# A gated delta net with attention and experts on one core: the first norm moved into the loading, four steps for attention's maxima, an output stage by two tiles, and another order of the delta net's steps

## The chip, the core and the metric

The kernel runs on one core of a Trainium2 chip. Its time is the device time of one execution in microseconds (us). Engines: PE is TensorE's matrix unit (PEld its weight loads), DVE VectorE, ACT ScalarE, POOL GpSimd, SP the engine that issues the DMAs (SPq its queue). Each runs its own queue in order, and they wait for each other by semaphores.

## What is computed

Eight batch rows of 512 tokens with 128 features go through a block with adaptive layer norms. Cut to what matters, the reference reads:

```python
mod = (silu(c) @ wmod).reshape(8, 6, 1, 128)      # sa, ca, ga, sb, cb, gb
ga, gb = sign(ga) * max(|ga|, .25), sign(gb) * max(|gb|, .25)
x = x + ga * delta_net(layernorm(x) * (1 + ca) + sa)
x = x + gb * ffn(layernorm(x) * (1 + cb) + sb)

# delta_net: 12 heads, 64 key and 128 value columns
q, k, v = (silu(causal_conv4(h @ W)) for W in (Wq, Wk, Wv))
g, beta = -exp(A_log) * softplus(h @ Wgk + dt_bias), sigmoid(h @ Wb + b_b)
q, k = l2norm(q) * SCALE, l2norm(k)
for t in tokens:
    S = S * exp(g_t)
    S = S + k_t (x) ((v_t - k_t . S) * beta_t)
    o_t = q_t . S
return (rmsnorm(o) * g_norm_weight * silu(h @ Wg)) @ Wo

# ffn: 16 heads of 8 columns, softmax over 512 keys, then the experts
X = X + softmax(q k' / sqrt(8)) v @ wo
X + shared(h2) + sum over the top 2 of 8 experts, weighted
```

## The kernel before

`build` calls `load_weights` and `start_pair(0)` once, each a block of its own that ends in a barrier. Then a loop takes a pair of batch rows in each of four iterations, through four stages with a barrier behind each: `delta_net` (L365), `attention` (L1356), `attention_output` (L1649) and `experts` (L1740). The experts' stage also fetches x of the next pair and makes its first norm, so that only the first pair's is outside the loop.

**Loading.** In `load_weights` (L89) SP issues 23 DMAs (L109 to L127), the weights of the delta net first, c and wmod tenth and eleventh, all counted on one semaphore. PE, DVE and ACT wait for all of them. Then ACT makes silu(c) (L173), PE turns it and multiplies it with wmod (L188), and DVE makes the masks (L205) and the modulation rows, clamped (L210 to L219); in between come copies of three small rows, an exponential of A_log (L177) and the scaling of Wo by the norm's weight (L201). POOL fills the constants meanwhile (to L168). `start_pair` (L223) fetches x in two DMAs (L237), DVE takes mean and variance of both halves (L261 to L266), PE spreads the modulation rows over the partitions (L291, L292) and ACT copies them (L278, L279), DVE scales and shifts (L271 to L273), PE turns (L295) and ACT copies (L282, L285).

**Delta net.** A pair is four units, each half a sequence (4 chunks of 64 tokens of both rows together) of 6 of the 12 heads. For each chunk the recurrence is solved as a triangular system. A unit's steps on PE are twelve convolutions (L561, tap products on DVE L1055), turns of their results (L577), sums over segments of the gates (L568 and L569; the right-hand sides are made on POOL, L1265), the turns of keys and queries (L586), the keys' products (L597), the selection of the system's blocks (L610), and their inversion, which starts with a substitution on POOL and DVE and ends with small products (L643, L653). The chunks' steps come next: the solve (L721), the update of the state (L736, on DVE L1164), the read (L748) and the output (L761), the gate (L705), and on POOL the square (L1330), power (L1333) and product (L1337) of the output's norm, then the turn (L771), the projection by Wo (L780) and the sum with x (L1184, L1185). The residual is DVE L1152. Every engine's queue is merged from several streams of steps. The table `M` gives each kind of step an offset for each of the four units, and a step's place is its unit's or chunk's time plus its offset; nothing else sets the order. PE's results share a ring of two PSUM banks, filled in the order of the same marks.

**The second norm** runs in the delta net's tail in three parts: tiles 0 to 3 (512 columns), 4 to 6 (384) and 7 (128). A part is a first block on DVE (L1224 to L1230, mean and variance), a power on POOL (L1345), a second block on DVE (L1233 to L1239, scale, shift and the sum of squares for attention's own norm), another power on POOL, a product on DVE (L1242), four, three or one turns on PE (L788) and a copy on ACT (L997). The tile's x must have its sum (L1185) before.

**Attention.** q and k are split into three bf16 parts that are laid into slots of 32 columns a head. ACT makes the first (L1560), `parts` (L1398) the other two, on DVE for q of row 0 and on POOL for the rest (L1404 to L1407). PE turns the slots by eights (L1457), ACT copies them (L1570), and DVE copies k of row 0 (L1641). Then come eight groups of four heads of one row. For a group PE makes scores for the maxima (L1473), DVE reduces them, eight reductions of two heads (L1616); `into_queries` splits the negated maxima into three slots of q (L1624 to L1629) and PE turns q again (L1484, copy on ACT L1575), so that the scores (L1497) come out with the maximum taken off. ACT exponentiates (L1600) and PE multiplies with v (L1511). The maxima of the next group run beside the scores of this one.

**Output stage.** PE turns the contexts (L1679), DVE divides by the sums, eight pairs of reciprocal and product (L1722, L1723), PE turns back (L1683), ACT copies by halves (L1703), PE multiplies with wo2 (L1689), DVE adds and makes the norm's squares (L1729 to L1732), POOL the power (L1714), DVE scales (L1736), PE turns (L1695) and ACT copies (L1706). SP fetches the expert weights under it (L1661).

## Time and profile before

| | us |
|---|---|
| median of 3 runs | 3018.16 (3014.08 to 3018.7) |
| profiled execution, its own time | 3006.78 |
| its span | 3005.2 |
| delta-net stage, iteration 1 (first matmul to the next stage's) | 472.7 |
| attention stage | 133.5 |
| output stage | 16.4 |
| experts' stage | 115.9 |
| busy over the span: PE, DVE, ACT, PEld, POOL | 2353.8, 1837.0, 1470.9, 1507.8, 990.3 |
| mean granted clock of TensorE | 0.877 |

A row of a timeline gives the start of an instruction, or of a run of like ones (x24), counted from the start of the span, their time together, engine and line, what is written and read, and in brackets how long the engine had been idle and who released it. Matmuls in fp32 go twice through the array, so that a source instruction can count double there. A row of the windows gives a stretch, its length, busy time and instructions of each engine, the granted clock of TensorE as a share of 2.4 GHz, the mean share of the DMA engines and what they moved. Stages are told apart by their first matmul: L540, L1518, L1679 and L1822. Names of tiles are those of the buffer, so one that shares a bank or was reused can stand under another's name (max_ps, sT_ps).

### The profile page before, as it was taken

To read this page: it belongs to the slowest core of one execution; us is meant where nothing else is said; L and a number is where in the kernel's file an instruction comes from. 1 tells how busy PE (TensorE), PEld (TensorE's weight loads), DVE (VectorE), ACT (ScalarE), POOL (GpSimd) and SP (SyncE) were. 2 spreads that over 40 slices of the span, in tenths; PEclk is the share of its full clock that TensorE was granted. 3 is DMA by queue.
4 is the path that set the end of the run, shared out by engine and by line. 5 is a ranking of instruction groups with operands and counts; after the bars stand their busy time and mean duration, and the time that the engine had idled before them with its cause. 6 is when DMAs were issued, how large, how long until landed. Compare 5 with 4: busy or idle time off the path is not lost. (4 is left out here: it accounts for less than half of the span.)

```text
span 3005.2 us, 72788 instructions
## 1 busy us (share of the span) xinstructions
PE 2353.8 (78%) x30475; PEld 1507.8 (50%) x30475; DVE 1837.0 (61%) x3856; ACT 1470.9 (49%) x2543; POOL 990.3 (33%) x1349
## 2 busy tenths in 40 slices
PE   3787886879678888587957888758895787975888
PEld 1455665326446566523634656642463465664245
DVE  3666655756457665585555767458465566645945
ACT  3556542752455564285245556437324554544832
POOL 1455553100244544400024554440003445543000
PEclk9789898889779888899978898889897889897979
DMA  2000000010000000001000000000100000000010
GB/s 59 2 2 2 3 3 1 1 55 1 9 2 2 2 2 3 1 1 55 1 9 2 2 2 3 3 1 1 55 1 9 2 2 2 3 2 1 1 55 8
DMA packets 35712, 27.63 MB, mean 9 GB/s; under 512 B 5022, under 2 KB 34726, under 8 KB 35366
## 3 DMA queue, kind: packets, MB, share of 16 engines
q1 hardware_dynamic: 35366, 22.75, 2.8%
q8 instruction: 250, 4.10, 0.6%
q14 instruction: 96, 0.79, 0.1%
HBM read 20.65 MB, written 2.10 MB: 8 GB/s over the span
## 5 line engine op out<-in xcount | busy, mean ns | idle before, releaser
L1055 DVE SCALAR_TENSOR_TENSOR conv_acc<-conv_ps,taps,conv_acc 128x506 f32<-128x506 f32 (+2 forms) x576 | 427.6, 744 | 143.7 <-ACT conv_acc L836 132.1
L1616 DVE TENSOR_REDUCE row_max<-max_ps 128x2 f32<-128x1024 f32 x256 | 303.7, 1221 | 45.3 <-PE max_ps L1473 43.5
L1600 ACT ACTIVATE probs<-sT_ps 128x512 f32<-128x512 f32 x512 | 268.5, 612 | 64.5 <-PE sT_ps L1497 64.4
L561 PE MATMUL conv_ps<-hT,w_kqv 128*128 128x512 f32 x384 | 247.3, 730 | 16.2 <-DVE conv_acc L1055 15.5
L1855 ACT ACTIVATE gate_silu<-gate_ps 128x512 f32<-128x512 f32 x144 | 85.7, 598 | 265.6 <-PE up_ps L1794 265.5
L1497 PE MATMUL sT_ps<-q_T,k_T 64*128 64x512 bf16 x512 | 164.4, 416 | 40.3 <-ACT probs L1600 27.9
L1330 POOL TENSOR_TENSOR o_sq<-o_tile 128x768 f32<-128x768 f32 x64 | 93.9, 1467 | 282.1 <-ACT o_tile L979 276.9
L577 PE MATMUL work_ps<-ident,conv_out 128*128 128x128 f32 x768 | 139.6, 313 | 55.7 <-ACT conv_out L853 36.7
L1265 POOL TENSOR_TENSOR seg_rhs<-g,tri 128x512 f32<-128x512 f32 x48 | 50.4, 1049 | 397.2 <-DVE g L1026 241.3
L1282 POOL TENSOR_TENSOR kq_ss<-kq_ss,minus_half 128x16 f32<-128x16 f32 x48 | 139.3, 2902 | 123.4 <-DVE kq_ss L1080 122.6
L836 ACT ACTIVATE conv_acc<-conv_ps,taps 128x512 f32<-128x512 f32 x192 | 132.1, 688 | 92.2 <-PE conv_ps L561 91.2
L1899 DVE TENSOR_TENSOR hidden<-up_ps,gate_silu 128x512 f32<-128x512 f32 x144 | 98.4, 690 | 128.3 <-ACT gate_silu L1855 128.3
L577 PEld LDWEIGHTS work_ps<-ident,conv_out 128*128 128x128 f32 x768 | 104.1, 161 | 140.2 <-issue 75.7
L1333 POOL TENSOR_TENSOR o_var<-o_var,minus_half 128x6 f32<-128x6 f32 x64 | 125.6, 1963 | 123.0 <-DVE o_var L1175 123.0
L1497 PEld LDWEIGHTS sT_ps<-q_T,k_T 64*128 64x128 bf16 x512 | 36.6, 95 | 246.2 <-ACT probs L1600 197.6
L1792 PE MATMUL gate_ps<-h2T,gate_up_w 128*128 128x512 f32 x288 | 155.9, 624 | 0.0
L1803 PEld LDWEIGHTS down_ps<-down_w,hidden 128*128 128x128 f32 x1152 | 139.3, 192 | 32.5 <-issue 32.5
L853 ACT ACTIVATE conv_out<-conv_acc 128x512 f32<-128x512 f32 x192 | 120.8, 629 | 68.7 <-PE work_ps L577 35.1
L1794 PE MATMUL up_ps<-h2T,gate_up_w 128*128 128x512 f32 x288 | 151.5, 608 | 0.0
L1511 PE MATMUL ctx_ps<-probs,v_and_one 128*32 128x512 f32 x1024 | 147.9, 652 | 2.7 <-ACT probs L1600 2.7
L1710 POOL COPY x_ffn<-x 128x1024 f32<-128x1024 f32 x4 | 4.2, 1044 | 436.9 <-POOLq L58 436.9
L705 PE MATMUL us<-wg,h_tiles 128*128 128x384 f32 x256 | 117.4, 588 | 32.7 <-DVE state L1164 32.7
(346 smaller groups left out, 5414.4 us busy)
## 6 DMA issues: line engine op xcount, KB each, us to landing
gate_up_w<-in_L_ffn_e_gate SPq DMA_DIRECT2D x4, 1024.0 KB, 5.6
gate_up_w<-in_L_ffn_e_up SPq DMA_DIRECT2D x4, 1024.0 KB, 7.9
down_w<-in_L_ffn_e_down SPq DMA_DIRECT2D x8, 512.0 KB, 8.7
x<-in_L_attn_hidden_states SPq DMA_DIRECT2D x10, 256.0 KB, 4.1
out<-h_ffn SPq DMA_DIRECT2D x16, 128.0 KB, 2.5
w_kqv<-in_L_attn_Wv SPq DMA_DIRECT2D x1, 768.0 KB
wg<-in_L_attn_Wg SPq DMA_DIRECT2D x1, 768.0 KB
wo<-in_L_attn_Wo SPq DMA_DIRECT2D x1, 768.0 KB
```

Source lines behind the costliest of these rows:

```text
L561: pe.matmul(conv(b), t.w[:, w * 128:(w + 1) * 128], t.hT[:, :, PAD + start:PAD + start + N], start=True, stop=True).then_inc(conv_ps, 1)
L577: m = pe.transpose(o[:, c * 128:(c + 1) * 128], sl[:, b % 2, c, :, :].rearrange("p s t -> p (s t)"), t.ident[:, :])
L836: a.activation(ac[:, b % 2, :, :], conv(b), ACT.Copy, scale=t.taps[:, w, PAD:PAD + 1]).then_inc(conv_init, 1)
L1055: ve.scalar_tensor_tensor(out=ac[:, b % 2, :, d:N], in0=conv(b)[:, :, 0:N - d], scalar=t.taps[:, w, j:j + 1], in1=ac[:, b % 2, :, d:N], op ...
L1282: g_.tensor_tensor(flat, flat, t.mhalf[:, 0:4 * HALF], ALU.pow).then_inc(rs_done, 1)
L1497: pe.matmul(score_bank("score", n)[:, :], t.kT[rows2[r], s, h2, keys * 128:(keys + 1) * 128], t.qT[rows2[r], s, h2, :], start=True, stop=T ...
L1511: last = pe.matmul(cx[32 * j:32 * j + 32, :], t.va[:, s, keys, 4 * g + j, :], pt[:, M % PR, j, :], start=keys == 0, stop=keys == TQ - 1)
L1600: a.activation(pt[:, M % PR, e, :], score_bank("score", n)[:, :], ACT.Exp).then_inc(exp_ok, 1)
L1616: v.tensor_reduce(mx[:, s, q, h:h + 2], mb[u % 2][:, :, :], AX, ALU.max).then_inc(max_ok, 1)
L1792: pe.matmul(gp[k % 3][:, :], t.wgu[:, e, 0, f * 128:(f + 1) * 128], t.h2T[:, b * 512:(b + 1) * 512], start=True, stop=True)
L1794: pe.matmul(up[k % 3][:, :], t.wgu[:, e, 1, f * 128:(f + 1) * 128], t.h2T[:, b * 512:(b + 1) * 512], start=True, stop=True).then_inc(gu_ps, 1)
L1803: m = pe.matmul(bank("down", n)[:, c * 128:(c + 1) * 128], hid[:, n % 2, f, c * 128:(c + 1) * 128], t.wdn[:, e, f, :], start=f == 0, stop= ...
```

## The change

Four things. In the loading, one function `load_and_start` replaces the two: c, wmod and x are loaded first and each group of loads has its own semaphore; DVE, PE and ACT wait for what they use; the norm of the first pair runs in the same block, Wo's scaling comes last, and one barrier is gone.

```diff
+            sp.dma_start(crow[:, :], src["L0_c"]).then_inc(mod_in, 16)
+            sp.dma_start(wmod[:, :], src["L0_wmod"]).then_inc(mod_in, 16)
+            for s in range(2):
+                sp.dma_start(t.x[s * CK:(s + 1) * CK, :, :],
+                             src["L0_attn_hidden_states"][s:s + 1, :, :].rearrange("a (c t) d -> t (a c) d", t=CK)).then_inc(x_in, 16)
+            for name, at in (("L0_attn_dt_bias", 0), ("L0_attn_b_b", NH), ("L0_attn_A_log", 2 * NH)):
+                sp.dma_start(row[:, at:at + NH], src[name].rearrange("(a c) -> a c", a=1)).then_inc(rows_in, 16)
+            sp.dma_start(t.wgb[:, 0:NH], src["L0_attn_Wgk"]).then_inc(loaded, 16)
+            sp.dma_start(t.wgb[:, NH:2 * NH], src["L0_attn_Wb"]).then_inc(loaded, 16)
+            sp.dma_start(gnw[:, :], src["L0_attn_g_norm_weight"].rearrange("(p a) -> p a", a=1)).then_inc(scale_in, 16)
+            sp.dma_start(t.wo[:, :, :], src["L0_attn_Wo"].rearrange("(h p) d -> p h d", p=DV)).then_inc(scale_in, 16)
...
-        NLOAD = 16 * 23
+            sp.wait_ge(loaded, 16 * 16)
...
                 m = pe.matmul(misc_ps[0:B, 2 + c, 0:384], cT[:, :], wmod[:, c * 384:(c + 1) * 384], start=True, stop=True)
             m.then_inc(mod_ps, 1)
+            pe.wait_ge(rows_in, 48)
+            pe.matmul(misc_ps[:, 0, 0:3 * NH], t.ones[0:1, :], row[:, :], start=True, stop=True).then_inc(row_done, 1)
+            pe.wait_ge(sel_ok, 1)
+            pe.wait_ge(mod_rows, 1)
+            pe.matmul(ps[:, 0, :], sel[:, :], t.mod[:, 0:512], start=True, stop=True)
+            pe.matmul(ps[:, 1, 0:256], sel[:, :], t.mod[:, 512:768], start=True, stop=True).then_inc(mod_ok, 1)
...
             v.wait_ge(consts, 2)
-            v.wait_ge(row_done, 1)
-            link(v.tensor_copy(t.hrow[:, :], misc_ps[:, 0, 0:2 * NH]))
-            v.tensor_copy(t.nA[:, :], misc_ps[:, 0, 2 * NH:3 * NH]).then_inc(a_log, 1)
-            v.wait_ge(nA_done, 1)
-            link(v.tensor_scalar(t.nA[:, :], t.nA[:, :], -1.0, None, ALU.mult))
-            link(v.tensor_scalar(t.wo[:, :, :].rearrange("p h d -> p (h d)"), t.wo[:, :, :].rearrange("p h d -> p (h d)"),
-                                 gnw[:, 0:1], None, ALU.mult))
             link(v.tensor_copy(t.identb[:, :], t.ident[:, :]))
...
+                centred(b)
+            v.wait_ge(row_done, 1)
+            link(v.tensor_copy(t.hrow[:, :], misc_ps[:, 0, 0:2 * NH]))
+            v.tensor_copy(t.nA[:, :], misc_ps[:, 0, 2 * NH:3 * NH]).then_inc(a_log, 1)
             v.wait_ge(modbc, 2)
```

In attention the constant in k's slots is -1.0 instead of 1.0, so the maxima are stored as they are: `into_queries` has four steps instead of six, the last of which subtracts straight into the slot. `parts` merges its last two steps the same way. The groups are now described by a list with a table of places, `SPREAD`; for groups of four heads the order from the second phase on is the same as before. In the first phase k of row 0 is turned first, in all four banks, then q; ACT copies k's first two and q's last three, DVE k's last two and q's first; the first maxima wait for three of DVE's and two of ACT's copies.

```diff
-        link(eng.tensor_tensor(groups(r), groups(r), mid, ALU.subtract))
-        return eng.tensor_copy(*spread(r, s, w, 2))
+        return eng.tensor_tensor(e[:, :, (Q_EIGHTS, K_EIGHTS)[w][2].start, :], groups(r), mid, ALU.subtract)
 
     def turn_bank(n):
-        return tb[n % 4 if n < 2 * TQ else n % 2]
+        return tb[n if n < TQ else n % 2]
...
-            for n in range(2 * TQ):
+            for n in range(TQ + 2):
                 turned(n)
-            pe.wait_ge(tr_ok, TQ)
-            pe.wait_ge(k0_ok, TQ)
-            for u in range(EACH):
+            pe.wait_ge(tr_ok, 2)
+            pe.wait_ge(k0_ok, 3)
+            maxima(0)
+            maxima(1)
+            turned(TQ + 2)
+            pe.wait_ge(tr_ok, 3)
+            maxima(2)
+            turned(TQ + 3)
+            maxima(3)
+            for u in range(TQ, FIRST[1]):
+                if u % 2 == 0:
+                    pe.wait_ge(tr_ok, 2 + u // 2)
                 maxima(u)
-                turned(2 * TQ + u)
-            maxima(EACH)
-            maxima(EACH + 1)
+                for n in range(2):
+                    turned(2 * TQ + 2 * (u - TQ) + n)
...
-                v.wait_ge(max_ok, EACH * (i + 1))
-                mlink(v.tensor_scalar(m, m, -1.0, None, ALU.mult))
+                m, rest = mx[:, s, :, hs], mr[:, :, 0:n]
+                v.wait_ge(max_ok, FIRST[i + 1])
                 mlink(v.tensor_copy(q[:, :, :, MAX_AT], m))
-                mlink(v.tensor_tensor(mr[:, :, :], m, q[:, :, :, MAX_AT], ALU.subtract))
-                mlink(v.tensor_copy(q[:, :, :, MAX_AT + 1], mr[:, :, :]))
-                mlink(v.tensor_tensor(mr[:, :, :], mr[:, :, :], q[:, :, :, MAX_AT + 1], ALU.subtract))
-                v.tensor_copy(q[:, :, :, MAX_AT + 2], mr[:, :, :]).then_inc(neg_ok, 1)
+                mlink(v.tensor_tensor(rest, m, q[:, :, :, MAX_AT], ALU.subtract))
+                mlink(v.tensor_copy(q[:, :, :, MAX_AT + 1], rest))
+                v.tensor_tensor(q[:, :, :, MAX_AT + 2], rest, q[:, :, :, MAX_AT + 1], ALU.subtract).then_inc(neg_ok, 1)
...
-                        v.memset(t.kx[:, s, :, MAX_AT:MAX_AT + 3], 1.0).then_inc(blank, 1)
+                        v.memset(t.kx[:, s, :, MAX_AT:MAX_AT + 3], -1.0).then_inc(blank, 1)
             parts(v, link, 0, 0, re[:, 0, :]).then_inc(q0_ok, 1)
-            for q in range(TQ):
-                v.wait_ge(tr_ps, 2 * q + 2)
-                v.tensor_copy(t.kT[:, 0, :, q * 128:(q + 1) * 128], turn_bank(2 * q + 1)).then_inc(k0_ok, 1)
+            for n, o in ((2, t.kT[:, 0, :, 256:384]), (3, t.kT[:, 0, :, 384:512]), (TQ, t.qT[:, 0, :, 0:128])):
+                v.wait_ge(tr_ps, n + 1)
+                v.tensor_copy(o, turn_bank(n)).then_inc(k0_ok, 1)
```

In the output stage the pairs of reciprocal and product work on two tiles at once, and the product with wo2 waits for each half's copy.

```diff
-            pe.wait_ge(cT_ok, 2)
             for c in range(TILES):
+                pe.wait_ge(cT_ok, c // 4 + 1)
                 m = pe.matmul(ps[:, 6 + c // 4, (c % 4) * 128:(c % 4 + 1) * 128], cT[:, c, :], t.wo2[:, :],
                               start=True, stop=True)
                 if c % 4 == 3:
...
+            for k in range(TILES // 2):
+                v.wait_ge(cx_ps, k + 1)
+                cs = slice(2 * k, 2 * k + 2)
+                z = ps[:, 2 * (k % 2):2 * (k % 2) + 2, :].rearrange("p c (h z) -> p c h z", h=AH)
+                link(v.reciprocal(rc[:, cs, :], z[:, :, :, AD]))
+                v.tensor_tensor(cn[:, cs, :, :], z[:, :, :, 0:AD], bc(rc[:, cs, :].unsqueeze(3), 128, 2, AH, AD),
```

In the delta net only the table `M` is another; P, LAG and all steps are the same. Two of its lines:

```diff
-    state_mm=(-10.0942, -18.0644, -52.3917, -89.4457), solve_mm=(0.7155, 0.6048, 0.6116, 8.2453),
+    state_mm=(-50.786, -30.1357, -41.9704, -139.5488), solve_mm=(0.6999, 1.0789, 1.4448, 9.2421),
...
-    sec_pow0=(9.8062, 49.5514, -28.2304, 0), sec_c=(-2.4822, 19.4157, 13.9789, 0),
+    sec_pow0=(-4.2263, 19.7608, -26.3038, 0), sec_c=(2.715, -1.5277, 10.8027, 0),
```

What the table moves is shown by the orders of the instructions. Lines of the delta net stand 14 lower in the changed kernel (L1345 is now L1331). First POOL at the end of the delta net (o_sq, o_var, o_tile: the norm of a chunk's output; inverse_work: the second norm's powers), before:

```order
L1345 TENSOR_TENSOR inverse_work<-inverse_work,minus_half 128x4
L1330 TENSOR_TENSOR o_sq<-o_tile 128x768
L1333 TENSOR_TENSOR o_var<-o_var,minus_half 128x6
L1337 TENSOR_TENSOR o_tile<-o_tile,o_var 128x768
L1330 TENSOR_TENSOR o_sq<-o_tile 128x768
L1333 TENSOR_TENSOR o_var<-o_var,minus_half 128x6
L1337 TENSOR_TENSOR o_tile<-o_tile,o_var 128x768
L1345 TENSOR_TENSOR inverse_work<-inverse_work,minus_half 128x4
L1345 TENSOR_TENSOR inverse_work<-inverse_work,minus_half 128x3 x2
L1345 TENSOR_TENSOR inverse_work<-inverse_work,minus_half 128x1 x2
```

and now:

```order
L1331 TENSOR_TENSOR inverse_work<-inverse_work,minus_half 128x4
L1316 TENSOR_TENSOR o_sq<-o_tile 128x768
L1319 TENSOR_TENSOR o_var<-o_var,minus_half 128x6
L1323 TENSOR_TENSOR o_tile<-o_tile,o_var 128x768
L1331 TENSOR_TENSOR inverse_work<-inverse_work,minus_half 128x4
L1316 TENSOR_TENSOR o_sq<-o_tile 128x768
L1319 TENSOR_TENSOR o_var<-o_var,minus_half 128x6
L1323 TENSOR_TENSOR o_tile<-o_tile,o_var 128x768
L1331 TENSOR_TENSOR inverse_work<-inverse_work,minus_half 128x3 x2
L1331 TENSOR_TENSOR inverse_work<-inverse_work,minus_half 128x1 x2
```

The power of part 1's second block (128x4, the second of the two) has moved ahead of the last chunk's square, power and product. Next DVE in the same place, behind the residual of the last chunk but one, before:

```order
L1152 SCALAR_TENSOR_TENSOR v<-ks,neg_Gam,v 128x128 x6
L1233 TENSOR_TENSOR h_ffn<-h_ffn,inverse_work 128x512
L1234 TENSOR_TENSOR h_ffn<-h_ffn,mod_rows 128x512
L1235 TENSOR_TENSOR h_ffn<-h_ffn,mod_rows 128x512
L1237 TENSOR_TENSOR inverse_work<-h_ffn 128x512
L1238 TENSOR_REDUCE inverse_work<-inverse_work 128x4
L1239 TENSOR_SCALAR inverse_work<-inverse_work 128x4
L1184 TENSOR_TENSOR o_sq<-work_ps,mod_rows 128x128
L1185 TENSOR_TENSOR x<-x,o_sq 128x128
```

and now, behind the last chunk's:

```order
L1138 SCALAR_TENSOR_TENSOR v<-ks,neg_Gam,v 128x128 x6
L1219 TENSOR_TENSOR h_ffn<-h_ffn,inverse_work 128x512
L1220 TENSOR_TENSOR h_ffn<-h_ffn,mod_rows 128x512
L1221 TENSOR_TENSOR h_ffn<-h_ffn,mod_rows 128x512
L1223 TENSOR_TENSOR inverse_work<-h_ffn 128x512
L1224 TENSOR_REDUCE inverse_work<-inverse_work 128x4
L1225 TENSOR_SCALAR inverse_work<-inverse_work 128x4
L1170 TENSOR_TENSOR o_sq<-work_ps,mod_rows 128x128
L1171 TENSOR_TENSOR x<-x,o_sq 128x128
```

Part 1's second block (L1233 to L1239, now L1219 to L1225) is issued one chunk later. Further on, around the last chunk's sum, before:

```order
L1185 TENSOR_TENSOR x<-x,o_sq 128x128
L1233 TENSOR_TENSOR h_ffn<-h_ffn,inverse_work 128x384
L1234 TENSOR_TENSOR h_ffn<-h_ffn,mod_rows 128x384
L1235 TENSOR_TENSOR h_ffn<-h_ffn,mod_rows 128x384
L1237 TENSOR_TENSOR inverse_work<-h_ffn 128x384
L1238 TENSOR_REDUCE inverse_work<-inverse_work 128x3
L1239 TENSOR_SCALAR inverse_work<-inverse_work 128x3
L1242 TENSOR_TENSOR inverse_work<-h_ffn,inverse_work 128x384
L1224 TENSOR_REDUCE inverse_work<-x 128x1
```

and now:

```order
L1223 TENSOR_TENSOR inverse_work<-h_ffn 128x384
L1224 TENSOR_REDUCE inverse_work<-inverse_work 128x3
L1225 TENSOR_SCALAR inverse_work<-inverse_work 128x3
L1170 TENSOR_TENSOR o_sq<-work_ps,mod_rows 128x128
L1171 TENSOR_TENSOR x<-x,o_sq 128x128
L1228 TENSOR_TENSOR inverse_work<-h_ffn,inverse_work 128x384
L1210 TENSOR_REDUCE inverse_work<-x 128x1
L1211 TENSOR_SCALAR inverse_work<-inverse_work 128x1
```

The last chunk's sum (L1184, L1185, now L1170, L1171) has gone behind part 2's second block. Then PE, where unit 0's first solve (L721, now L707) meets unit 1's segment sums (L568, now L554) and key products (L597, now L583), before:

```order
L568 MATMUL work_ps<-seg_rhs,later 128x512
L569 MATMUL work_ps<-neg_mask,ident_bf 128x512
L577 MATMUL work_ps<-ident,conv_out 128x128 x4
L653 MATMUL work_ps<-inverse_work 32x32 x48
L561 MATMUL conv_ps<-hT,w_kqv 128x512
L586 MATMUL work_ps<-ident,keys_work 128x128 x8
L577 MATMUL work_ps<-ident,conv_out 128x128 x4
L597 MATMUL work_ps<-kq_T 64x128 x16
L721 MATMUL us<-v,inverse_T 64x128 x12
L736 MATMUL us<-v,k_end 64x128 x12
L761 MATMUL ks<-v,qk 64x128 x12
L561 MATMUL conv_ps<-hT,w_kqv 128x512
```

and now:

```order
L563 MATMUL work_ps<-ident,conv_out 128x128 x4
L554 MATMUL work_ps<-seg_rhs,later 128x512
L555 MATMUL work_ps<-neg_mask,ident_bf 128x512
L554 MATMUL work_ps<-seg_rhs,later 128x512
L555 MATMUL work_ps<-neg_mask,ident_bf 128x512
L554 MATMUL work_ps<-seg_rhs,later 128x512
L555 MATMUL work_ps<-neg_mask,ident_bf 128x512
L707 MATMUL us<-v,inverse_T 64x128 x12
L722 MATMUL us<-v,k_end 64x128 x12
L747 MATMUL ks<-v,qk 64x128 x12
L547 MATMUL conv_ps<-hT,w_kqv 128x512
L583 MATMUL work_ps<-kq_T 64x128 x16
```

The segment sums have moved behind unit 0's small products, and the key products behind solve, update, output and a convolution. At unit 1's first solve it is the solve that has moved, behind the three segment sums and the key products; at unit 2's it has moved behind a projection (L780) and the third segment sum.

## Rows read from the trace of the kernel before

**Rows 1.** Windows: start and end, length, busy us and instructions per engine, clock, DMA share

```profile
48.90:521.60 472.70, 362.22 (x6339) 262.66 (x6339) 288.49 (x645) 237.44 (x417) 224.22 (x309) 0.87 0.01 2
521.60:655.10 133.50, 110.83 (x752) 38.91 (x753) 95.02 (x126) 100.34 (x167) 15.32 (x13) 0.89 0.00 1
655.10:671.50 16.40, 9.18 (x64) 7.71 (x65) 9.39 (x26) 2.57 (x4) 3.69 (x4) 0.85 0.75 217
...
787.40:1261.50 474.10, 365.61 (x6338) 265.54 (x6338) 288.56 (x645) 237.41 (x417) 224.42 (x308) 0.85 0.01 2
```

**Rows 2.** Timeline of the loading and the first norm, all engines: start, us, instruction, idle before

```profile
8.95 0.26 POOL L168 MEMSET g_masked<- 128x192 f32 x1
...
18.08 0.31 ACT L173 ACTIVATE c_silu<-c_row 8x128 f32<-8x128 f32 x1 [15.98 <-DMA norm_w<-in_L_ffn_norm_w]
...
19.07 2.73 PE L188 MATMUL misc_ps<-wmod_sb,c_silu_T 128*8 128x384 f32 x4 [0.27 <-ACT c_silu_T L175]
...
22.10 1.80 DVE L205 TENSOR_SCALAR neg_mask<-tri 128x64 bf16<-128x64 f32 x8
...
29.64 0.21 DVE L252 COPY sel<-pick 8x128 f32<-8x128 f32 x1 [0.99 <-PEq L58]
...
34.70 0.69 DVE L261 TENSOR_REDUCE ln_st<-x 128x4 f32<-128x512 f32 x1 [4.85 <-DMA x<-in_L_attn_hidden_states]
...
48.92 3.58 PE L540 MATMUL ks<-wgk_wb,h_tiles 128*128 128x24 f32 x16 [2.50 <-PEq L58]
```

**Rows 3.** Timeline of attention's first phase, iteration 1, PE, POOL and ACT

```profile
532.69 0.61 PE L1457 MATMUL sT_ps<-ident_bf,q_slots 128*128 128x128 bf16 x8 [3.08 <-DVE q_slots L1407]
...
544.38 0.61 POOL L1407 CAST k_slots<-qk_rest 128x512 bf16<-128x512 f32 x1
...
552.00 1.02 ACT L1575 ACTIVATE q_T<-sT_ps 128x1024 bf16<-128x1024 bf16 x1 [2.53 <-PE sT_ps L1484]
```

**Rows 4.** Timeline between two groups of heads, iteration 1, DVE and PE

```profile
577.13 0.18 DVE L1624 TENSOR_SCALAR row_max<-row_max 128x16 f32<-128x16 f32 x1
...
590.37 0.62 PE L1484 MATMUL sT_ps<-ident_bf,q_slots 128*128 128x128 bf16 x8 [0.31 <-DVE q_slots L1629]
```

**Rows 5.** Timeline of the output stage, iteration 1, DVE, PE and ACT

```profile
659.51 0.29 DVE L1723 TENSOR_TENSOR ctx_n<-ps_c,rec_sum 128x128 f32<-128x128 f32 x1
...
660.88 2.05 PE L1689 MATMUL ps_c<-wo_ffn,ctx_nT 128*128 128x128 f32 x16 [0.69 <-ACT ctx_nT L1703]
...
670.05 0.69 ACT L1706 ACTIVATE h2T<-ps_c,norm_w 128x512 f32<-128x512 f32 x1 [0.91 <-PE ps_c L1695]
```

**Rows 6.** Windows: one microsecond near the end of the output stage, iteration 1

```profile
668.00:669.00 1.00, 0.52 (x3) 0.12 (x3) 0.69 (x1) 0.55 (x1) 0.11 (x1) 0.50 0.02 6
```

**Rows 7.** Timeline of the delta net's tail, iteration 1, DVE and POOL

```profile
495.57 0.29 DVE L1184 TENSOR_TENSOR o_sq<-work_ps,mod_rows 128x128 f32<-128x128 f32 x1 [4.73 <-PE work_ps L780]
...
497.98 1.47 POOL L1330 TENSOR_TENSOR o_sq<-o_tile 128x768 f32<-128x768 f32 x1 [5.97 <-ACT o_tile L979]
...
504.19 1.01 POOL L1345 TENSOR_TENSOR inverse_work<-inverse_work,minus_half 128x4 f32<-128x4 f32 x1
...
505.23 0.69 DVE L1242 TENSOR_TENSOR inverse_work<-h_ffn,inverse_work 128x512 f32<-128x512 f32 x1 [3.73 <-POOL inverse_work L1345]
...
509.37 0.29 DVE L1184 TENSOR_TENSOR o_sq<-work_ps,mod_rows 128x128 f32<-128x128 f32 x1 [0.81 <-PE work_ps L780]
...
514.47 0.28 DVE L1224 TENSOR_REDUCE inverse_work<-x 128x1 f32<-128x128 f32 x1
```

**Rows 8.** Timeline of PE around unit 0's first solve, iteration 1

```profile
165.84 1.38 PE L597 MATMUL work_ps<-kq_T 64*64 64x128 f32 x26 [0.16 <-ACT kq_T L906]
...
167.34 1.52 PE L721 MATMUL us<-v,inverse_T 64*64 64x128 f32 x21
...
171.56 1.13 PE L561 MATMUL conv_ps<-hT,w_kqv 128*128 128x512 f32 x2
```

**Rows 9.** Windows: PE at one level of its clock, iteration 1

```profile
146.00:164.00 18.00, 14.81 (x161) 8.07 (x156) 3.05 (x8) 10.75 (x18) 7.61 (x24) 0.50 0.01 2
```

410 lines of the change are left out of this document (193 added, 217 removed).

## The prediction

> **What bounds the kernel now.** I read the windows by stage first [rows 1]. A delta-net stage takes 472.70 us, in which PE, the busiest engine, works 362.22; attention takes 133.50 with PE 110.83, DVE 95.02 and ACT 100.34; the output stage takes 16.40 with PE 9.18 and DVE 9.39. No engine fills its stage, so what counts is which wait ends last at each hand-over. The timelines of the hand-overs that the change touches came next: the loading [rows 2], attention's first phase [rows 3], the step from one group of heads to the next [rows 4], the output stage [rows 5, 6] and the delta net's tail and a piece of its middle [rows 7, 8]. The kernel runs its four iterations one after the other, each behind a barrier, so a microsecond saved on the last chain of a stage counts four times, and one in the loading once.
>
> **The loading, once.** Before, nothing starts until the last of 23 loads has landed, at 18.08 [rows 2]. DVE then makes the masks (eight operations from 22.10, 1.80 us) and the modulation rows (16 operations, from 23.90 to 28.65: the copy at 29.64 had been idle for 0.99). Only then, in a second block, x is fetched; it has landed at 34.70, is normalised, shifted and turned, and the delta net's first matmul is at 48.92, 14.2 later, a barrier included. Now c and wmod are the first two loads and x the next two. What gates the start is POOL, whose last constant is written at 8.95+0.26 = 9.2. From ScalarE's silu to the end of the product with wmod it takes 18.08 to 21.80 = 3.7, with room for the masks on DVE beside it. So the product is ready at about 12.8 and the rows, 4.75 long, at 17.5. Behind them come the same 14.2 from the mean of x to the first matmul, DVE's late copies of the head's rows (three small ones, 0.7) and 1.3 of waiting that I estimate, since ScalarE's spread of the rows stands behind the exponential of A_log and its table load. That makes 33.7 instead of 48.9: **-15.2**. The loads are no cover that fails: even with x's whole wait of 4.85 on top of 18.1 all has landed at 23, ahead of the first user. Bounds -12 (the product with wmod held up by loads) and -17 (no waiting behind the exponential).
>
> **Attention's first phase.** PE's first turn waits 3.08 us, for q's third part, which DVE makes [rows 3]; k's come from POOL, which gets its input earlier. Now k's four turns go first and use the wait, the first maxima need three of the eight copies less, and each split loses a step, on POOL the L1407 of 0.61. What then comes last is the second row's k: POOL ends its fourth step at 544.99 (544.38+0.61); with 0.6 less per split and an input that ScalarE hands over about a microsecond earlier I get 543.2. From there two turns, a pair of maxima, its reduction, four short steps and the turn back, together 5.4, lead to the copy that ends at 549.6 instead of 553.02 [rows 3]: **-3.4**. Bounds -1.5 (only POOL's own shortening counts) and -5 (all of PE's wait and the steps).
>
> **Four steps for the maxima.** A step is 0.18 long [rows 4], so two fewer free at least 0.36 of DVE a group. But PE waits for the last of them only 0.31 (the turn at 590.37); with that gone its own queue of scores and values comes last and covers the rest. So 0.31 for each of 7 groups, **-2.2**. Bounds -1.5 and -3; without the cover of PE's queue it would be the latter. Both edits together: -5.6 an iteration, **-22.4** for four.
>
> **The output stage.** The last of eight pairs of reciprocal and product ends at 659.80 [rows 5]. Four wider pairs save overheads, but PE's turns feed them, and the first waits for its second tile: I take 0.3, one short operation. The product with wo2 waits 0.69 at 660.88, for the second copy of ScalarE; its first half will wait for the first alone, so 0.6 of this goes. **-0.9** an iteration, -3.6 in all; bounds 0 and -1.3. The expert weights move under this stage. At 668 to 669 the DMA engines' share is 0.02 [rows 6], and the last copy ends at 670.05+0.69 = 670.7 [rows 5]: 2.7 us of margin, so they don't take over.
>
> **The delta net's tail.** DVE waits 3.73 us at 505.23 for POOL's power at 504.19, which stands on POOL's queue behind the last chunk's square (497.98), power and norm [rows 7]. Parts 2 and 3 of the second norm hang behind that wait: part 2's second block comes only after the last chunk's sum (509.37, which follows from PE's projection and stays), and part 3 starts at 514.47. In the new order part 1's second block (six operations, five of 0.69 as the one at 505.23: 3.9 us) is issued behind the last residual and fills the 4.73 us in which DVE idles ahead of 495.57; its power goes ahead of the last chunk's square on POOL, which idles 5.97 us there. So the product at 505.23 and part 2's first block come 3.73 earlier, the first part's wait is gone, and part 2's second block and its power lie ahead of the last chunk's sum instead of behind it. Of the 5.10 us from that sum to part 3 the sum itself (0.6) and part 2's product (under 0.5) remain: part 3 starts at 510.4. **-4.0** an iteration, -16. What is late next is the last chunk's own chain, which nothing here shortens: bound -4.5 (part 3 right behind the sum at 510.0). The other bound is 0.
>
> **The delta net's middle.** No instruction is added or removed; the rows of all four engines come in another order. At unit 0's first solve [rows 8] small products of the next unit's keys (1.38) go ahead of the solve (1.52), update, output and a convolution, which ends at 172.69. Afterwards the solve is about 1 us earlier and the products about 4 later. At unit 1's and unit 2's it is the other way round: the solve goes behind key products or a projection and segment sums. Such swaps cancel unless one of them lies on a chain, and the rows don't show which does; PE's sum is the same. I take **-1** an iteration, -4, near the middle of the bounds -8 and +6: about half of the 5.35 us from 167.34 to 172.69 for each of the three hand-overs between units, to either side.
>
> **Sum.** -15.2 - 22.4 - 3.6 - 16.0 - 4.0 = -61.2 us. The profiled execution took 3006.78 us (span 3005.2), 0.38% less than the median of the runs, 3018.16; the terms don't depend on that, so I take them off the median: **2957 us**. All lower ends together (-17, -32, -5.2, -18, -32) give -104, all upper ones (-12, -12, 0, 0, +24) nothing.
>
> The granted clock was 0.50, that is 1.2 GHz, from 146 to 164 us [rows 9], in which PE worked 14.81 of 18.00, and 0.87 over the stage; the second delta-net stage had 0.85, and PE 3.4 us more work in a stage 1.4 longer [rows 1]. My sum leaves the clock as it is.
> The Trainium skill, TensorE: Matmul & The Clock Gate (Part 1: The HAM clock gate), states that the throttled state is the default and that activity releases it, idleness brings it back. This case's rows agree only in part: in the stretch at 0.50 PE was busy for 82% of the time. By that rule shorter pauses would pay twice; that is the rival "clock" below.
>
> **The rivals.**
> *Slower: what is moved back.* At each of three hand-overs something goes behind other work: unit 1's key products behind solve, update, output and a convolution (167.34 to 172.69, 5.35 us [rows 8]), then the solves of units 1 and 2 behind products and segment sums. If the chain of what is deferred ends last each time, 3 hand-overs in 4 iterations lose as much: +64, with the other terms -57.2: 3025. It decides from 57.2/12 = 4.8 us a hand-over. For it: PE idles 110 us a stage [rows 1], so chains through several engines come last. Against: at the place shown PE hardly waits for the products' input (0.16 at 165.84), and what goes back in one chain goes forward in the other. 4%.
> *The tail keeps its length.* The new place on DVE holds up the sums or the state of the last chunks, or the power still comes late: 2973. For it: DVE's queue is in order and the block now stands between the last residual and the last chunk's variance. Against: the idle time ahead of 495.57. 11%.
> *Attention's first phase keeps its length*, bound by ScalarE's thirteen copies and splits: 2957 + 13.6 = 2971. 5%.
> *The middle closes gaps.* Of 110 us of PE's idle time in a stage 7 go: -28 instead of -4, 2933. For it: the gaps are there; against: no row shows one whose releaser comes earlier by this. 18%.
> *The clock.* The mean granted clock of the delta-net stage rises by 0.03. From 0.85 to 0.87 PE had 3.4 us less work; 0.03 makes 5 a stage, -20: 2937. 7%. That it falls by as much gives 2977, which the range holds as well.
>
> **Numbers.** My forecast, 2957, has 55%. The range 2920 to 2990 takes in all rivals but the slower one, and the bounds of the terms short of all their ends at once. About 0.2%, 6 us, is what a measurement of this kernel can tell from no change. Slower by more: the first rival, 4%. Within it: the first rival at about 5 us a hand-over, or three terms at their upper ends, 2%. Faster: 94%.
>
> **What would show it.** Right: the first delta-net matmul near 33.7; the first copy of turned-back queries ends some 28.0 after the stage's first matmul (31.4 before), and an attention stage near 128; the output stage 15.5; DVE's wait for POOL's power in the tail gone and the last part's first reduction 4 us nearer to the last chunk's projection; a delta-net stage of 467 to 469. Wrong: a delta-net stage outside 460 to 475 means the middle's order mattered; a tail whose longest wait is again one for POOL's power; a start above 38; a granted clock more than 0.02 away from 0.87.

## The result, and the profile after

The changed kernel takes 2885.72 us (median of four runs, 2877.64 to 2900.73) against 3016.12 (3009.76 to 3018.7) for the kernel before: ratio 0.9577, 95% interval 0.9542 to 0.9611. That is 130 us less; the forecast was 61 less, 2957, with a range of 2920 to 2990, and the result lies below it. Its profiled execution took 2877.64 us with a span of 2875.9; the granted clock was 0.894 over the span. Split at the first matmuls of each stage, sums over the four iterations, us:

| | before | after | difference | forecast |
|---|---|---|---|---|
| until the first delta-net matmul | 48.9 | 32.9 | -16.0 | -15.2 |
| delta net | 1899.0 | 1826.0 | -73.0 | -20.0 |
| attention | 530.4 | 489.6 | -40.8 | -22.4 |
| output | 67.1 | 67.1 | 0.0 | -3.6 |
| experts | 459.7 | 460.3 | +0.6 | 0 |

The windows of the stages after, iteration 1, and the second delta-net stage (columns as in [rows 1]):

```profile
32.92:487.46 454.54, 349.63 (x6332) 254.97 (x6339) 288.28 (x645) 237.43 (x417) 223.62 (x309) 0.88 0.01 2
487.46:609.62 122.16, 105.71 (x752) 39.03 (x753) 90.05 (x108) 101.01 (x168) 13.02 (x11) 0.93 0.00 1
609.62:627.20 17.58, 10.29 (x65) 8.90 (x65) 8.79 (x18) 2.57 (x4) 3.66 (x4) 0.79 0.70 201
743.80:1196.60 452.80, 348.61 (x6332) 253.42 (x6338) 288.15 (x645) 236.03 (x416) 223.64 (x309) 0.88 0.01 2
```

In the delta net DVE, ACT and POOL work as long as before; PE works 12.6 us less in a stage (362.22 before) for the same instructions. The part of the stage in which PE is idle fell from 110.5 to 104.9 us. So the 18 us of this stage are mostly PE's own busy time, a thing the prediction's sum left alone.

**The loading**, timeline after:

```profile
9.81 2.73 PE L214 MATMUL misc_ps<-wmod_sb,c_silu_T 128*8 128x384 f32 x4 [0.27 <-ACT c_silu_T L193]
12.57 0.28 DVE L254 COPY mod<-misc_ps 8x128 f32<-8x128 f32 x1 [1.01 <-PE misc_ps L214]
17.22 0.67 DVE L237 TENSOR_REDUCE ln_st<-x 128x4 f32<-128x512 f32 x1
24.96 0.69 DVE L276 TENSOR_TENSOR cen<-cen,ln_st 128x512 f32<-128x512 f32 x1 [1.04 <-ACT mod_rows L198]
32.92 0.38 PE L526 MATMUL ks<-wgk_wb,h_tiles 128*128 128x24 f32 x1 [2.59 <-PEq L58]
```

The product with wmod is ready at 12.57 (forecast 12.8), the rows at 17.2 (17.5), x waits for nobody (no wait ahead of L237, 4.85 in [rows 2]), the wait behind ACT's spread of the rows is 1.04 (my estimate was 1.3), and the first matmul is at 32.92 (33.7).

**Attention's first phase and the step between groups**, timeline after; the copy of the queries that were turned back ends at 515.15, 27.69 after the stage's start, and was 31.42 before:

```profile
502.79 1.15 POOL L1397 TENSOR_TENSOR q_slots<-qk_rest,q_slots 128x512 bf16<-128x512 f32 x1
...
507.77 1.16 POOL L1397 TENSOR_TENSOR k_slots<-qk_rest,k_slots 128x512 bf16<-128x512 f32 x1
...
514.13 1.02 ACT L1569 ACTIVATE q_T<-sT_ps 128x1024 bf16<-128x1024 bf16 x1
...
536.79 0.21 DVE L1621 CAST q_slots<-row_max 128x16 bf16<-128x16 f32 x1
...
537.80 0.62 PE L1471 MATMUL sT_ps<-ident_bf,q_slots 128*128 128x128 bf16 x8
```

The turn at 537.80 no longer waits for DVE (0.31 in [rows 4]), as forecast. Once the groups run evenly, it takes 11.46 us from one to the next instead of 11.84.

**The output stage**, first the turns of the contexts before, then the same stage after:

```profile
655.13 3.69 PE L1679 MATMUL ps_c<-ident,ctx 128*128 128x128 f32 x32 [1.84 <-PEq L58]
```

```profile
609.62 5.51 PE L1674 MATMUL ps_c<-ident,ctx 128*128 128x128 f32 x32 [1.49 <-PEq L58]
...
616.04 0.44 PE L1679 MATMUL ps_c<-ident,ctx_n 128*128 128x128 f32 x2 [0.26 <-DVE ctx_n L1720]
616.32 2.01 PE L1685 MATMUL ps_c<-wo_ffn,ctx_nT 128*128 128x128 f32 x16
```

The wait of 0.69 ahead of the product with wo2 is gone, as forecast. But the same 32 turns took 5.51 us instead of 3.69, since the stage began at the lower level of the clock (0.79 over the stage, 0.85 before): that took back what the edit gave.

**The delta net's tail**, POOL and DVE after:

```profile
464.53 1.01 POOL L1331 TENSOR_TENSOR inverse_work<-inverse_work,minus_half 128x4 f32<-128x4 f32 x1 [3.73 <-DVE inverse_work L1225]
466.77 1.47 POOL L1316 TENSOR_TENSOR o_sq<-o_tile 128x768 f32<-128x768 f32 x1 [1.23 <-ACT o_tile L965]
```

```profile
478.81 0.28 DVE L1170 TENSOR_TENSOR o_sq<-work_ps,mod_rows 128x128 f32<-128x128 f32 x1
479.86 0.56 DVE L1228 TENSOR_TENSOR inverse_work<-h_ffn,inverse_work 128x384 f32<-128x384 f32 x1 [0.44 <-POOL inverse_work L1331]
480.34 0.28 DVE L1210 TENSOR_REDUCE inverse_work<-x 128x1 f32<-128x128 f32 x1
```

The first part's power runs ahead of the last chunk's square, DVE's wait of 3.73 at the product is gone (the 3.73 above is POOL's own, ahead of the power), and part 3 starts 1.53 behind the last sum (480.34 less 478.81) instead of 5.10 [rows 7]. From that sum to the next stage's first matmul it is 8.65 us instead of 12.23, 3.6 less. But the sum itself comes later: it now follows part 2's second block on DVE without a pause, where it had waited 0.81 for PE [rows 7], and it starts 12.04 us behind the last chunk's square (466.77) instead of 11.39. From that square to the next stage it is 20.69 us instead of 23.62: the tail gives -2.9, forecast -4.0.

### The profile page after: what moved, and what is told of

The parts are those of the page before. It is cut to its first block and busy times, and to the rows that moved or that the text cites. A ratio compares the mean times of both kernels' runs of the same rounds, so it can differ in the third digit from the quotient of the medians.

```text
span 2875.9 us, 72634 instructions
## 1 busy us (share of the span) xinstructions
PE 2284.8 (79%) x30451; PEld 1476.8 (51%) x30475; DVE 1812.7 (63%) x3752; ACT 1473.7 (51%) x2547; POOL 977.4 (34%) x1337
## 5 line engine op out<-in xcount | busy, mean ns | idle before, releaser
L547 PE MATMUL conv_ps<-hT,w_kqv 128*128 128x512 f32 x384 | 253.9, 748 | 4.4 <-DVE conv_acc L1041 3.9
L1483 PE MATMUL sT_ps<-q_T,k_T 64*128 64x512 bf16 x512 | 156.6, 392 | 42.9 <-ACT probs L1598 30.3
L1498 PE MATMUL ctx_ps<-probs,v_and_one 128*32 128x512 f32 x1024 | 139.9, 619 | 2.7 <-ACT probs L1598 2.7
L1150 DVE SCALAR_TENSOR_TENSOR state<-state,gam_all,us 128x128 f32<-128x128 f32 x336 | 91.6, 341 | 76.2 <-PE ks L747 76.0
```

The source lines that it names most:

```text
L547: pe.matmul(conv(b), t.w[:, w * 128:(w + 1) * 128], t.hT[:, :, PAD + start:PAD + start + N], start=True, stop=True).then_inc(conv_ps, 1)
L1483: pe.matmul(score_bank("score", n)[:, :], t.kT[rows2[h % 2], s, h // 2, keys * 128:(keys + 1) * 128], t.qT[rows2[h % 2], s, h // 2, :], st ...
L1498: last = pe.matmul(cx[p:p + 32, :], t.va[:, s, keys, h + j, :], pt[:, M % PR, j, :], start=keys == 0, stop=keys == TQ - 1)
```

## The experiments

The profile alone can't say how much of -73 is the tail and how much the middle, nor which of two edits shortened attention's first phase. "Before" in a ratio is the kernel before on the same chip.

### Each part alone

**a_start**: before with `load_and_start`. 

> The kernel before with load_and_start alone. Step theory (the sum of the path): the first delta-net matmul moves from 48.9 to about 33 us and the rest keeps its length, so -16 us, 3000, ratio 0.9947. Rival (what starts earlier changes the clock of the stages behind): more than 25 us either way from 3016. In both the stages have the lengths of before.


Measured 2988.47, 0.9917 (0.989 to 0.9944), which is -25 us (-33 to -17); first delta-net matmul at 32.9. The term stands by the profile; the ratio shows some us more, and no run says where from.

**b_four**: before with the new `into_queries` and `parts`, in the old first phase. 

> The kernel before with the four steps of into_queries and the shorter split alone; attention's first phase keeps its old order. Step theory: a group of heads takes 11.5 us instead of 11.84 in the steady part (-0.38 each, -2.7 an iteration) and the first phase loses about 1.5, so -4 an iteration, -17 in all, 2999. Rival, the clock: the shorter waits also take away the stretches at 1.2 GHz in the second and third group and in the last one, then -8 an iteration, -32, 2984.


Measured 2988.25, 0.9917 (0.9887 to 0.9947), -25 us, between the two theories. Its four attention stages take 499.5 us, against 530.4 before and 489.6 in the changed kernel.

**b_first**: before with the new order of the first phase, but with the six steps and the longer split. 

> The kernel before with the new order of attention's first phase alone (k turned first, fewer copies waited for), six steps and the long split. Step theory: the turned-back copy of the first group starts about 2 us earlier, nothing else moves: -2 an iteration, -8 in all, 3008. Rival, the clock: PE works closer together in the phase, the stretches at 1.2 GHz in the next two groups go, -5 an iteration, -20, 2996.


Measured 3013.25, 0.9987 (0.9964 to 1.001), -11 to +3 us: not told from none, nor from the 8 us of the first theory; the clock's 20 are excluded.

**d_order**: before with the new table `M`. 

> The kernel before with the new table M alone. By the changed kernel's delta-net stages: 457 us instead of 475 a stage, -73 in all, 2943, ratio 0.976; 3.5 of the 18 a stage lie in the tail behind the last chunk's output, the other 14 ahead of it. Rival (a part of the stage's gain came with the earlier start or with attention's new order): a stage above 465, over 2975. Attention and output keep the lengths of before if the clock of a stage depends on its own work; if not, they move by over 2 us a stage.


Measured 2946.88, 0.9781 (0.9749 to 0.9813), -66 us where tail and middle together were forecast at -20. Its stages have 1843.8 us of delta net, and the windows of two of them read:

```profile
48.77:507.56 458.79, 352.88 (x6339) 257.16 (x6339) 288.21 (x645) 237.72 (x417) 223.27 (x309) 0.88 0.01 2
...
2226.56:2681.92 455.36, 347.91 (x6338) 254.54 (x6339) 288.06 (x645) 237.08 (x417) 223.21 (x309) 0.88 0.01 2
```

By the two profiles (1899.0 before) it is -55. The profiled execution of before was one with short stages: six kernels with the old table (before, a_start, b_four, b_first and, below, b_split and c_output) have 1910 us of delta net on average, which makes it -66, as the ratio has it. The ratios of the four parts give -25, -25, -4 and -66 us, and the next one -4, together -124 against the whole change's -128, so the parts add up and the miss has its seat mainly in the table.

**c_output**: before with the new output stage alone. 

> The kernel before with the output stage by two tiles alone. My forecast was -0.9 an iteration, -3.6 in all; the changed kernel's stages read 16.0 where the clock is as before and 17.5 where it is lower, so I now expect -0.4 an iteration, 16.0 instead of 16.4, and nothing that the total can show. Rival (the stage waits for the expert weights): 16.4 with PE's or DVE's waits moved only.


Measured 3003.64, 0.9987 (0.9962 to 1.0013). Two of its output stages:

```profile
661.41:679.82 18.41, 11.82 (x65) 10.61 (x65) 8.78 (x18) 2.57 (x4) 3.65 (x4) 0.69 0.67 193
1406.46:1422.16 15.70, 8.66 (x64) 7.30 (x65) 8.78 (x18) 2.57 (x4) 3.65 (x4) 0.88 0.77 226
```

At 0.88 the stage takes 15.70; the old one took 16.38 both at 0.85 (before) and at 0.88 (a_start): -0.7, near the forecast's -0.9. At 0.69 it takes 18.41, 2.7 more. The edit's gain is real and smaller than the step between the clock's levels.

### Tail against middle

**d_tail**: the old table with the new tail alone, three numbers of `M`; PE's and ACT's orders stay.

```diff
-    sec_pow0=(9.8062, 49.5514, -28.2304, 0), sec_c=(-2.4822, 19.4157, 13.9789, 0),
+    sec_pow0=(9.8062, 49.5514, -28.2304, 0), sec_c=(1.0, 2.0, 13.9789, 0),
-    sec_d=(-42.1104, -59.9818, -40.358, 0), sec_pow1=(19.4239, -16.316, 3.8034, 0),
+    sec_d=(-42.1104, -59.9818, -40.358, 0), sec_pow1=(11.0, -16.316, 3.8034, 0),
```

> The kernel before with three numbers of M changed (sec_c of parts 1 and 2, sec_pow1 of part 1), so that DVE's and POOL's rows of the second norm stand in the tail as in the changed kernel, and PE's, ACT's and all rows ahead of the tail stay. Order theory: the time from the last chunk's output to attention falls by 3.5 us a stage, -14 in all, 3002, ratio 0.9954, and PE's idle time in a stage by as much (from 110 to 107). Rival (the tail is worth nothing without the new order ahead of it): no change.


Measured 3000.08, 0.9973 (0.995 to 0.9997): -8, with an interval of -15 to -1; the forecast's -16 lies just outside, the 4 times 2.9 of the chain inside. From the last chunk's square to the next stage it takes 20.7 us in each of its four stages (23.6 before), and PE's wait ahead of the last turns (L788) fell from 8.6 to 5.9 us a stage.

**d_mid**: the new table with the old tail (`sec_c` -0.5 and 5.0, `sec_pow1` 3.0). 

> The kernel before with the new table, but those three numbers set so that the second norm's rows stand as before: the new order of the middle without the new tail. Order theory: the delta-net stage is 3.5 us longer than with the whole table, -69 + 14 = -55, 2961, ratio 0.982. Of the 14 us a stage some 2 are idle time of PE that is gone and some 12 are PE's own work, the same instructions, that reads shorter since more of it ran at 2.4 GHz. Rival (middle and tail only pay together): above 2975.


Measured 2948.19, 0.981 (0.9777 to 0.9843): -57 us from the middle alone, 14 a stage, where I had 1. By its profile a stage is 12.8 us shorter than before, on average of the four: 2.9 less of PE's idle time and 9.9 less of its busy time.

### What the middle's gain is made of

PE's lines before and in d_order, stage 1 (columns: line, shapes, count, then busy us and mean ns, then idle before it and for whom):

```profile
L561 PE MATMUL conv_ps<-hT,w_kqv 128*128 128x512 f32 x96 | 62.9, 744 | 4.5 <-DVE conv_acc L1055 4.5
...
L721 PE MATMUL us<-v,inverse_T 64*64 64x128 f32 x384 | 26.4, 282 | 8.2 <-ACT gate L966 8.2
...
L568 PE MATMUL work_ps<-seg_rhs,later 128*128 128x512 f32 x24 | 17.5, 819 | 8.3 <-POOL seg_rhs L1265 5.1 <-ACT decay L893 2.4 <-ACT inverse_work L945 0.8
```

```profile
L561 PE MATMUL conv_ps<-hT,w_kqv 128*128 128x512 f32 x96 | 62.4, 737 | 1.8 <-DVE conv_acc L1055 1.7
...
L721 PE MATMUL us<-v,inverse_T 64*64 64x128 f32 x384 | 27.1, 289 | 4.1 <-ACT gate L966 4.1
...
L568 PE MATMUL work_ps<-seg_rhs,later 128*128 128x512 f32 x24 | 14.9, 708 | 6.2 <-POOL seg_rhs L1265 4.7 <-ACT decay L893 1.1 <-ACT inverse_T L954 0.4
```

Waits shrink in three places (2.7 for DVE's tap products, 4.1 at the solves, 2.1 at the segment sums) and grow at the turns (L577, 12.2 to 17.0) and elsewhere. The other part is busy time: the same 24 segment sums take 819 ns each before and 708 after. On average of the four stages PE's idle time is 111.0 us before and 105.5 in d_order (2.9 of that is the tail), its busy time 363.7 and 355.4.

The busy time is a matter of the clock. Averages of a stage, us, from the stages' windows and the stretches in which the trace has the clock at 1.2 GHz; in the first two rows, of the six kernels with the old table named above, and of the changed kernel, d_order and old_first (below):

| | stage | PE idle | PE busy | at 1.2 GHz | PE busy in that | busy, less half of that |
|---|---|---|---|---|---|---|
| old table | 477.5 | 109.8 | 367.7 | 148 | 119.6 | 307.9 |
| new table | 457.8 | 104.5 | 353.3 | 120 | 92.2 | 307.2 |
| before | 474.8 | 111.0 | 363.7 | 138 | 110.0 | 308.7 |
| d_order | 460.9 | 105.5 | 355.4 | 125 | 96.8 | 307.0 |
| warm_b (below) | 484.7 | 91.4 | 393.3 | 125 | 105.5 | 340.5 |

At 1.2 GHz a matmul takes nearly twice as long (eight of L1511, before: 1.93 us at 646.67 and 1.07 at 650.15), so the last column estimates what PE would be busy at the full clock throughout. It is the same for both tables within 1 us. Of the 20 us between the tables 5 are idle time and 14 are busy time, and nearly all of those 14 are matmuls that ran at 2.4 GHz and not at 1.2. The same old table takes 472 to 483 us a stage from run to run, with PE busy 362 to 373, and here too it is the time at 1.2 GHz (124 to 166 us) that differs.

So is it the pauses that set the clock? **warm_b** and **warm_a** are the kernels before and after with small products in PE's pauses: into the ring's free bank, ahead of each wait for an input, 446 in a stage.

```diff
+            def filler(o, n):
+                for _ in range(n):
+                    pe.matmul(o[:, 0:128], t.identb[:, :], t.identb[:, :], start=True, stop=True)
...
+                emptied(pe, kind, u, b)
+                filler(o, 2)
                 pe.wait_ge(silu, 12 * u + b + 1)
-                emptied(pe, kind, u, b)
```

> The kernel before with matmuls that do nothing: in the delta net PE fills each bank of the ring, once it is free, with 2 to 10 products of 128 columns in bf16 that the real work overwrites, before it waits for its input; some 420 a stage, 25 to 45 us of PE's time, most of it in waits. Clock theory: the granted clock of the delta-net stages rises from 0.85 to above 0.93 and the real instructions' busy time falls by over 15 us a stage; the stage itself, with the added work that no wait hides, ends anywhere from -15 to +10. Order theory (the clock follows from how the work is packed by the order and not from how busy PE is): the clock stays within 0.02 and the stage gets longer by the 10 to 25 us that are not hidden.

> The changed kernel with the same idle products. Clock theory: its delta-net stages have less to gain, since their clock is 0.87 already: 0 to +15 us a stage, so it stays at 2885 or ends up to 60 above. If the products bring it below 2870, it is the fastest version, and the change has left clock unused. Order theory: +10 to +25 a stage, above 2925.


Measured 3056.35, 1.016 (1.012 to 1.0199), and 2946.14, 0.981 (0.9772 to 0.9849), each slower than its own base (the changed kernel had 0.9577). The first stage of warm_b:

```profile
49.63:534.46 484.83, 395.63 (x6780) 292.31 (x6785) 288.20 (x645) 237.24 (x417) 223.58 (x309) 0.87 0.01 2
```

In this stage PE idles 89.2 us (110.5 before) and the clock is 0.87, as before. Over the four stages it rose a little, from 0.855 to 0.871, and in the changed kernel from 0.870 to 0.886 (warm_a); that is far from the 0.93 of the clock theory. Yet the time at 1.2 GHz, 125 us, is what the new table has in d_order. So filling pauses does raise the clock, by as much as the new table does, but the added products cost about 32 us of PE's work a stage (last column of the table above), more than that gives back.
The Trainium skill, TensorE: Matmul & The Clock Gate (Part 1: The HAM clock gate), states that the throttled state is the default and activity releases it. These traces agree with its direction: with 20 us less idle time a stage warm_b's clock rises by 0.016, and with 47 to 66 us more that of the mixed tables further down falls to 0.82 and below.

### Which swap carries it

**seg_one**: before with unit 1's three segment sums later (`seg_mm` 2.8683 to 4.1, `seg_exp` 3.4719 to 4.7). 

> The kernel before with two numbers of M changed (seg_mm and seg_exp of unit 1): on PE the three segment sums of unit 1 stand behind unit 0's small products and the next key turns, as in the changed kernel, not ahead of them; ACT's three exponentials move along; all else keeps its place. Theory of the placed work: the six long matmuls of 512 columns leave a stretch at 1.2 GHz and take 1.1 us a pair instead of 2.1, and the small products no longer wait behind three rounds with POOL, so PE reads some 3 us less work and unit 0's solve comes 5 us earlier; if that chain is what ends the units, the stage is 3 to 6 us shorter, -12 to -24 in all, 2985 to 2997. Rival (one move alone is taken back at the next hand-over, only the whole table pays): the first solve earlier, the last one not, no change within 6 us.


Measured 3006.95, 0.9995 (0.9973 to 1.0018). The sums' busy time fell from 17.6 to 15.0 us a stage, but PE's wait ahead of the solves (8.4) and the stage (476.2 us) are what they were.

**solves_later**: before with two marks changed.

```diff
-    state_mm=(-10.0942, -18.0644, -52.3917, -89.4457), solve_mm=(0.7155, 0.6048, 0.6116, 8.2453),
+    state_mm=(-10.0942, -18.0644, -52.3917, -89.4457), solve_mm=(0.7155, 0.8, 0.9, 8.2453),
```
 

> The kernel before with two marks of the delta net's table changed: solve_mm of unit 1 from 0.6048 to 0.8 and of unit 2 from 0.6116 to 0.9. On PE the first solve of unit 1 goes behind a turn, the first of unit 2 behind the third segment sum and its next three behind the turn of the last output; nothing else moves. Theory that the gain is in such swaps one by one: a part of the 14 us a stage shows, DN stage 465 to 472, 2960 to 2995 us. Theory that they only pay when all queues' orders fit together: within 6 us of before, 3003 to 3015. Rival (each mark alone costs, since the table before was a fitting set): slower, above 3020, as new_m_dve_back was by 6.5%.


Measured 3032.63, 1.0081 (1.0055 to 1.0107).

**named_swaps**: seg_one and solves_later together, with `kk0_mm` of unit 1 at 4.7 and `norms` of unit 2 at 3.0. 

> The kernel before with all swaps at the hand-overs that the prediction names and that can be made on their own: unit 1's segment sums and key products later (seg_mm 4.1, seg_exp 4.7, kk0_mm 4.7), the solves of units 1 and 2 later (0.8, 0.9), unit 2's sums of the keys' squares earlier on DVE (norms 3.0). One by one additive: 2960 to 2995 us. Only together with the rest of the new table: 3003 to 3015. Costs of their own: above 3020.


Measured 3041.83, 1.0104 (1.0073 to 1.0135): slower by 8 us a stage, though PE's wait at the solves fell there too (8.2 to 6.1).

Going the other way, from the new table back:

**new_m_dve_back**: the new table with old marks for `taps` and `norms` of units 1 to 3, `residual`, `new_state` and `kk0_out` of two units each or more (DVE), and `update_mm`, `solve_mm` (three each), `state_mm`, `gate_mm` and `seg_step`; it is DVE's order that moves. 

> Before with the new table of the delta net (2946.88 us, 0.978 of before), in which 32 marks have their old values again: those of the tap products, the keys' norms, the corrections of the keys' products on DVE for some units, and the gate, state and solve products where that moves nothing early. POOL's and ACT's orders stay almost those of the new table, DVE's goes back in many places (some 190 rows stand elsewhere than in either table's order), PE's changes at the unit hand-overs only in the order of neighbours. If the gain of the middle (about 14 us a stage) hangs on PE's order at the hand-overs, it stays: 2940 to 2960 us, PE idle 104 to 107 us a stage. If it hangs on DVE's order (tap products and norms ahead of the others), most of it goes: 2975 to 3000 us and PE idle at 108 to 113. If each swap carries a little, something between, 2955 to 2975.


Measured 3202.16, 1.0653 (1.0591 to 1.0714).

**new_m_half_back**: 141 marks old, by the same kinds and most of the convolutions', turns', selection's and inversion's. 

> As new_m_dve_back with 141 of the table's marks at their old values, on PE (convolutions, turns, selection, small products), ACT and DVE; the rest, among them the order of the second norm, stays new. About as far from the old order as from the new one on PE (214 and 172 rows elsewhere) and ACT. If one hand-over or one queue holds the gain, this version is at one of the two ends: about 2950 or about 3000 us. If the gain is the sum of many small swaps, it lies between, 2960 to 2990. If marks that don't fit together cost waits of their own, it is slower than both ends, above 3016.


Measured 3332.49, 1.1085 (1.1019 to 1.1151). First stages of the two:

```profile
49.11:578.58 529.47, 377.09 (x6338) 272.52 (x6339) 289.58 (x645) 239.99 (x419) 224.86 (x309) 0.82 0.01 2
```

```profile
49.27:601.23 551.96, 379.60 (x6338) 273.47 (x6339) 287.74 (x645) 236.56 (x417) 223.54 (x309) 0.82 0.01 2
```

In the first PE waits 11.8 us for tap products (4.5 before) and 20.0 for the state (8.1 before):

```profile
L561 PE MATMUL conv_ps<-hT,w_kqv 128*128 128x512 f32 x96 | 66.7, 783 | 11.8 <-DVE conv_acc L1055 11.8
...
L705 PE MATMUL us<-wg,h_tiles 128*128 128x384 f32 x64 | 29.0, 583 | 20.0 <-DVE state L1164 20.0
```

None of these versions shows a part of the gain: seg_one is level with before, all others are slower. What I take from it, argued and not shown, is that the table is one fitting set of orders for four queues, and that where one queue's order doesn't fit, the others wait for it. These are few of many possible mixtures; the new table changes 319 of its 352 numbers.

### Attention, taken apart

**b_split**: before with the shorter split alone.

```diff
-        link(eng.tensor_tensor(groups(r), groups(r), mid, ALU.subtract))
-        return eng.tensor_copy(*spread(r, s, w, 2))
+        return eng.tensor_tensor(e[:, :, (Q_EIGHTS, K_EIGHTS)[w][2].start, :], groups(r), mid, ALU.subtract)
```

> The kernel before with the shorter split alone (parts in three steps, into_queries still in six, the old first phase). Split theory: the first exponential of attention comes 3.5 us earlier (DVE's last two steps of 2.27 become one of 0.69, POOL's 1.77 become 1.16), the groups keep 11.84: -3.5 an iteration, -14, 3000. Rival (the four steps of the maxima did it): first exponential within 1 us of before, and no change.


Measured 2984.73, 0.9937 (0.9912 to 0.9962). Its attention stages take 126.2 us each, and the copy of the turned-back queries comes at

```profile
553.18 1.02 ACT L1574 ACTIVATE q_T<-sT_ps 128x1024 bf16<-128x1024 bf16 x1 [2.54 <-PE sT_ps L1483]
```

27.63 after the stage's start (526.57), as early as in the changed kernel (27.69), from this one line; it is 27.5 to 27.7 in all four iterations, against 30.8 to 31.5 before. Not all of that is the work that the line saves. The old phase, unchanged, took 28.62 us in the third iteration of d_mid. First rows of before, iteration 1, then of d_mid; the last of each is the window of the phase:

```profile
531.02 1.24 POOL L1404 TENSOR_TENSOR qk_rest<-qk_f,q_slots 128x512 f32<-128x512 f32 x1 [0.31 <-ACT q_slots L1560]
531.29 1.26 DVE L1407 CAST q_slots<-qk_rest 128x512 bf16<-128x512 f32 x1
533.64 1.06 PE L1457 MATMUL max_ps<-ident_bf,q_slots 128*128 128x128 bf16 x8
521.60:553.02 31.42, 22.52 (x204) 18.44 (x204) 22.35 (x30) 21.62 (x23) 15.32 (x13) 0.83 0.00 1
```

```profile
1974.82 1.43 POOL L1404 TENSOR_TENSOR qk_rest<-qk_f,q_slots 128x512 f32<-128x512 f32 x1 [0.58 <-ACT q_slots L1560]
1974.81 0.43 DVE L1407 CAST q_slots<-qk_rest 128x512 bf16<-128x512 f32 x1
1975.39 0.61 PE L1457 MATMUL sT_ps<-ident_bf,q_slots 128*128 128x128 bf16 x8 [1.97 <-DVE q_slots L1407]
1976.28 0.61 PE L1457 MATMUL max_ps<-ident_bf,q_slots 128*128 128x128 bf16 x8
1965.12:1993.74 28.62, 20.80 (x204) 16.80 (x204) 21.11 (x30) 21.30 (x23) 15.44 (x13) 0.90 0.00 1
```

The cast took 1.26 us where POOL's subtraction had begun 0.27 before it and 0.43 where both began together; PE then waited 3.08 [rows 3] and 1.97 us for it, and several of the turns behind the longer wait ran at 1.2 GHz (1.06 for eight, and 0.61 in d_mid). The shorter split has no such cast, and its turns stay at 0.61. So 2.8 of the 3.8 us are what this old phase could lose or not by itself, and about 1 is what the shorter split gains on its quickest form.

**old_first**: the changed kernel with b_four's attention, that is, without the new order of the first phase. 

> The changed kernel with attention's first phase in the old order (k and q turned in turn), its shorter steps kept. If the new order of the phase is worth nothing beside the shorter split: 2880 to 2890, level with the changed kernel, the first exponential at 28.3 after the stage's start instead of 29.0. If it carries the forecast's 2 us: 8 us slower than the changed kernel.


Measured 2891.09, 0.9615 (0.9586 to 0.9643), level with the changed kernel (0.9542 to 0.9611) within the intervals. Its copy of turned-back queries ends 26.9 to 27.2 us after the stage's start, in the changed kernel 27.0 to 28.0. Turning k first adds nothing that can be measured on top. None of the versions run beats the changed kernel.

The rest of attention's surplus is the clock. From the end of the last group's turned-back copy to the next stage, iteration 1 and iteration 2 before, then iteration 1 after:

```profile
639.42:655.13 15.71, 11.27 (x49) 1.77 (x49) 0.00 (x0) 9.35 (x18) 0.03 (x1) 0.78 0.00 1
1378.79:1392.01 13.22, 8.36 (x49) 1.79 (x49) 0.00 (x0) 9.35 (x18) 0.03 (x1) 1.00 0.00 1
```

```profile
596.76:609.62 12.86, 8.36 (x48) 1.79 (x49) 0.00 (x0) 9.35 (x18) 0.02 (x1) 0.99 0.01 1
```

The same code before takes 15.71 at 0.78 and 13.22 at 1.00; after, it takes 12.86 at 0.99. On average of the four iterations it is 15.5 before and 13.2 after. Other executions could have it otherwise: in old_first three of four took 17.1, in warm_a one took 17.7.

## Why the prediction was wrong, point by point

- **Loading, -15.2: right**, with its steps; -16.0 by the profile, both in the changed kernel and in a_start. (a_start's ratio says -25 us, -33 to -17.)
- **Attention's first phase, -3.4: the size was met, -3.7, with luck in it.** POOL's last step for the second row's k ended in the changed kernel where I had it (508.93, 21.5 after the stage's start; forecast 21.6), and the copy 6.2 behind it (forecast 6.4). But the new order isn't what it takes: the shorter split alone gets as far (b_split 27.63, changed kernel 27.69). I priced it by POOL alone; on DVE it takes 0.98 and 1.26 away and puts 0.69 in their place, so q's third part, for which PE waited 3.08 [rows 3], came 1.5 earlier, and the turns behind it stayed at the full clock. Against the old phase in its quick form (28.62) the changed kernel gains 0.9; the other 2.8 are a collision with POOL and turns at 1.2 GHz, which the forecast didn't have.
- **Four steps, -2.2: right in kind, -2.7** (seven times 11.84 less 11.46; the first one or two steps of a stage are longer and vary with the clock).
- **Attention as a whole, -5.6 an iteration: measured -10.2.** First phase and steps give 6.4; the other 3.8 are groups, the last one above all, that ran at the full clock after and not before. The sum "leaves the clock as it is", and here that first failed.
- **Output, -0.9: the edit gives -0.7** at equal clock (c_output) and nothing in the changed kernel, whose stage starts at the lower level two times in four (17.6 and 17.5 against 16.0).
- **Tail, -4.0: right in kind, -2.9.** Behind the last sum it gives 3.6; the sum itself, of which I said that it stays, comes 0.65 later, since part 2's second block stands ahead of it on DVE.
- **The delta net's middle, -1 an iteration: this is the step that failed.** It was worth about -14, and my own sign of it, a stage outside 460 to 475, is there (454.5). I argued that swaps at hand-overs cancel unless one lies on a chain, and put bounds of -8 and +6 by what a single hand-over shifts. Both ends were too near: a table of orders changes hundreds of positions in four queues, and three places of one queue don't bound it. The named swaps cost up to 8 us a stage, alone or together, and the two mixed tables 49 and 82; as a whole it gains 14. I also wrote that "PE's sum is the same": the products are, but their time isn't, and 9.9 of the 12.8 us of d_mid are in it. The bound had to come from the stage's whole idle time, 110 us [rows 1], and PE's time at 1.2 GHz.
- **The rivals.** "The middle closes gaps" (7 us of idle time, 2933, 18%) came about in part: the idle time fell by 5.5 in d_order, 2.9 of it the tail. "The clock" (mean clock up by 0.03, 2937, 7%) came about and was priced too low: in d_order it rose by 0.009 against the profile of before (0.855 to 0.864), and PE's busy time fell by 8.3 us a stage; between the averages of old and new table it rose from 0.845 to 0.869, and the busy time fell by 14.4, where I had 5. I had also priced each alone. Had both been taken together, the sum would have been 61 + 24 + 20 = 105, and with attention's 15 at the full clock 120; the range ended at 98. The slower rival didn't come about in the whole table, though its mechanism exists: the solves of units 1 and 2 moved back by themselves cost 24 us (solves_later).

What stays open: why PE stands at 1.2 GHz for 28 us less a stage by the new order, with only 5 us less of idle time. That a smoother supply raises the clock is argued; warm_b, in which 20 us less of idle time went with 12 us less at 1.2 GHz, speaks against the amount of idle time alone. Which positions of the table matter couldn't be separated by these runs.

## What to carry to other kernels

An order of several queues is worth what it is worth as a whole: local swaps in its diff can't be priced one by one, so give such a term bounds from the whole idle time of the busiest engine and let its busy time move as well. Where a stage hangs between two levels of TensorE's clock, look at the same code in several iterations and runs first: the spread there (13.22 against 15.71 us for the end of one stage, 28.62 against 31.42 for the start) is the size of gain or loss that any small edit may bring along. A merged last step of a conversion is cheapest to judge on the engine that the others wait for, not on the one that shows the instruction first.

## What the runs showed of the hardware

- The same instructions cost by the clock's level: 32 turns of 128x128 took 3.69 us and 5.51 us; the end of attention 13.22 us at 1.00 and 15.71 at 0.78; a delta-net stage 472 to 483 us in runs of the same table.
- PE's busy time in a delta-net stage, less half of what lay at 1.2 GHz, was 305 to 309 us in both tables and both mixtures of them, while the busy time itself went from 352 to 386.
- Small products in the pauses of PE took 20 us of idle time out of a stage and raised its clock from 0.855 to 0.871; the stage grew by 10 us.
- Idle time forced on PE by a poorly fitting order raised its busy time too, for the same matmuls: by 19 us a stage for 47 more of idle time (new_m_dve_back against d_order) and by 31 for 66 (new_m_half_back).
- On DVE the subtraction of 512 columns with a bf16 result straight into the slots took 0.69 us, where one in fp32 (0.98) and a cast (1.26) had stood. That cast took 1.26 us where a subtraction on POOL had begun 0.27 before it, and 0.43 where the two began together; POOL's then took 1.43 instead of 1.24.
